# Chunk order, filler products and the order of the global term's products in a four-layer float32 kernel on eight cores

### What does this kernel compute?

```python
def layer0(A, P1, P3, gamma, beta):            # the chunked first layer
    A1 = einsum('noi,bint->bont', P1, A)
    A3 = einsum('noi,bin->bon', P3, A.mean(-1))
    x = relu(A1 + 0.1 * A3[..., None])
    mean, var = x.mean((0, 2, 3)), x.var((0, 2, 3))   # over the whole batch
    return (x - mean) * rsqrt(var + 1e-5) * gamma + beta

def layer3(x, ...):                            # the last layer
    q, ctx, gates = split(x @ Wf + bf)
    for l, k in enumerate((k0, k1, k2)):
        ctx = gelu(dwconv(ctx, k)); ctx_all += ctx * gates[..., l:l+1]
    ctx_global = gelu(mean(ctx, (1, 2)))
    ctx_all += ctx_global * gates[..., 3:]
    x_out = q * (ctx_all @ Wh + bh)
    return layernorm(x_out) @ Wp + bp

x = x + layer0(gn(x)); x = x + layer1(gn(x)); x = x + layer2(gn(x)); x = x + layer3(gn(x))
```

### What does the change do?

- 17 instead of 24 warm-up products ahead of the first sums.
- ScalarE: the squares of chunk 3 come before `copy_rows(0)`, and the mean squares of chunk 2 before `relu(0)`. TensorE: `means0(2)` before `add_rows(0)`, the second half of `sums0` of chunk 3 before `layer0(1)`.
- In chunks 6 and 7 `row_factors` comes before `layer0`.
- 7 fillers before and 8 after the batch norm's small product.
- 9 instead of 14 fillers ahead of the global term (with 3 more behind them, as before).
- The global term's four products are issued together, as the first into the banks of quarters 1 to 3, on four row groups of 32; the modulators' other products add to them.

```diff
--- before.py
+++ after.py
@@ -85,7 +85,7 @@
 
 BUSY = {(0, 0): (1, 3), (1, 0): (0, 3), (1, 1): (2, 3)}
 
-WARM = 24
+WARM = 17
 UNIT = {(job, s): u for job, s, u in JOBS}
 
 
@@ -436,10 +436,10 @@
             mean_squares(1)
             squares(2)
             deviations(1)
+            squares(3)
             copy_rows(0)
+            mean_squares(2)
             relu(0)
-            mean_squares(2)
-            squares(3)
             deviations(2)
             copy_rows(1)
             relu_squares(0)
@@ -1118,12 +1118,12 @@
             sums0(2, 0)
             sums0(2, 1)
             row_factors(0)
+            means0(2)
             add_rows(0)
             sums0(3, 0)
-            means0(2)
+            sums0(3, 1)
             layer0(1)
             constants(1)
-            sums0(3, 1)
             row_factors(1)
             means0(3)
             add_rows(1)
@@ -1131,8 +1131,12 @@
             sums0(4, 1)
             for ch in range(2, NCH):
                 constants(ch)
-                layer0(ch)
-                row_factors(ch)
+                if ch < NCH - 2:
+                    layer0(ch)
+                    row_factors(ch)
+                else:
+                    row_factors(ch)
+                    layer0(ch)
                 if ch + 2 < NCH:
                     means0(ch + 2)
                 add_rows(ch)
@@ -1144,8 +1148,14 @@
             pe.wait_ge(sem("cen_set"), 1)
             mm(ps[:, 0, 0:P], CEN[:, :], WPC[:, :])
             mm(ps[:, 1, 0:1], WT[:, WPI, :], BC[:, LB:LB + 1]).then_inc(sem("wpc_mm"), 1)
+            def keep_clock(bank, times):
+                for _ in range(times):
+                    mm(ps[:, bank, 0:2 * P], ident, WT[:, 0:2, :].rearrange("p a n -> p (a n)"))
+
+            keep_clock(3, 7)
             pe.wait_ge(sem("bnsum_ready"), 1)
             mm(ps[:, 2, 0:2], rowm, small[:, 0:2]).then_inc(sem("bn_mm"), 1)
+            keep_clock(3, 8)
             pe.wait_ge(sem("wpc_ready"), 1)
 
             def open_unit(job, s):
@@ -1342,7 +1352,7 @@
 
             pe.wait_ge(sem("conv_out1"), 4)
             pe.wait_ge(sem("conv_out2"), 2)
-            stay_busy(1, 14)
+            stay_busy(1, 9)
             pe.wait_ge(sem("lines_summed"), 1)
             stay_busy(1, 3)
             pe.wait_ge(sem("gmask_ready"), NS)
@@ -1351,10 +1361,13 @@
 
             def modulator(n):
                 pe.wait_ge(sem("zt_ready"), n + 1)
-                mm(ps[:, 4 + n, :], WT[:, WHA, :], columns(ZT[:, TOK * (n // 2):TOK * (n // 2 + 1)], n), True, False)
-                pe.wait_ge(sem("gwh_ready"), 1)
-                mm(ps[:, 4 + n, :], GWH[quarter[n], :], columns(GROW[quarter[n], :], n), False, True
-                   ).then_inc(sem("mod_mm"), 1)
+                z = columns(ZT[:, TOK * (n // 2):TOK * (n // 2 + 1)], n)
+                last = mm(ps[:, 4 + n, :], WT[:, WHA, :], z, n == 0, n > 0)
+                if n == 0:
+                    pe.wait_ge(sem("gwh_ready"), 1)
+                    for m in range(2 * NS):
+                        last = mm(ps[:, 4 + m, :], GWH[quarter[m], :], columns(GROW[quarter[m], :], m), m > 0, m == 0)
+                last.then_inc(sem("mod_mm"), 1)
 
             def centre(n):
                 pe.wait_ge(sem("xo_ready"), n + 1)
```

### Where does the old version spend its time?

One profiled execution on the slowest core, in us unless ns is written; L12 is line 12 of the kernel. 1 busy time (PEld: TensorE's weight loads), 2 busy tenths in 40 slices (PEclk: granted clock), 3 DMA queues, 4 the chain that ended last, 5 costly groups with the idle time before them and its releaser, 6 DMA issues.

```text
span 246.7 us, 6545 instructions; the slowest of 8 cores (241.6 to 246.7 us)
## 1 busy us (share of the span) xinstructions
PE 209.2 (85%) x2620; PEld 130.9 (53%) x2620; DVE 158.4 (64%) x266; ACT 135.0 (55%) x190; POOL 27.9 (11%) x25
## 2 busy tenths in 40 slices
PE   6998798969966329999998879888799989999991
PEld 6874444535544227236533436343399989983330
DVE  2158869994998455573187987856863367975133
ACT  2154579992876665585547410033799996131352
POOL 0000303363000000000000020002700000020033
PEclk9999999997999955899999999999999999999997
DMA  6985405695000000000029940000005950000013
GB/s 177 325 282 178 145 29 174 182 291 194 3 4 0 3 1 0 0 3 5 3 72 335 284 166 0 0 3 0 0 3 166 299 223 3 3 0 0 0 43 128
DMA packets 3772, 22.96 MB, mean 93 GB/s; under 512 B 544, under 2 KB 800, under 8 KB 2080
## 3 DMA queue, kind: packets, MB, share of 16 engines
q1 hardware_dynamic: 3744, 22.56, 28.8%
HBM read 21.51 MB, written 1.05 MB: 91 GB/s over the span
## 4 chain that ended last, share of the span: by engine, by line
PE 63%; ACT 11%; DVE 10%; issue 8%; DMA 5%; POOL 1%; DVEq 0%; ACTq 0%; POOLq 0%; SPq 0%
PE ps L1016 63%; DMA BANDS<-band 5%; ACT WORK L478 2%; ACT R L401 2%; ACT WORK L375 1%; ACT R L473 1%; DVE st L763 1%; POOL gm L341 1%; DVE WORK L789 1%; DVE WORK L923 1%; ACT JUNK L414 1%; ACT XBS L484 1%; DVE PAIRS L615 1%; DVE XBS L853 1%; DVE BANDS L929 1%
## 5 line engine op out<-in xcount | busy, mean ns | idle before, releaser
L1016 PE MATMUL ps<-WORK,WT 64*64 64x512 f32 (+1 forms) x256 | 44.0, 614 | 3.5 <-ACT WORK L478 2.1
L478 ACT ACTIVATE WORK<-ps,BC 128x1024 f32<-128x1024 f32 x24 | 26.1, 1113 | 22.6 <-PE ps L1016 22.6
L1016 PE MATMUL ps<-BANDS 128*64 128x128 f32 x576 | 34.6, 279 | 2.6 <-DVE BANDS L929 1.5
L1016 PEld LDWEIGHTS ps<-BANDS 128*64 128x64 f32 x576 | 33.6, 178 | 4.2 <-issue 4.2
L1016 PEld LDWEIGHTS ps<-WORK,WT 64*64 64x64 f32 (+1 forms) x256 | 13.3, 142 | 24.8 <-issue 24.5
L1016 PE MATMUL ps<-WORK,P 64*64 64x256 f32 x256 | 17.3, 411 | 4.2 <-ACT R L401 4.0
L552 ACT ACTIVATE BANDS<-ps 64x512 f32<-64x512 f32 x32 | 19.2, 599 | 0.3
L633 DVE TENSOR_TENSOR WORK<-WORK,R 128x2048 f32<-128x2048 f32 x8 | 18.3, 2285 | 1.6 <-ACT R L391 1.5
L1016 PE MATMUL ps<-WT,KC 128*128 128x256 f32 x68 | 18.2, 417 | 0.0
L665 DVE TENSOR_REDUCE CSUM<-WORK 128x32 f32<-128x2048 f32 x8 | 18.2, 2277 | 0.0
L1016 PE MATMUL ps<-WORK,SHARE 128*32 128x256 f32 x256 | 16.1, 383 | 0.6 <-ACT WORK L375 0.6
(11 more groups left out here) (151 smaller groups left out, 308.6 us busy)
## 6 DMA issues: line engine op xcount, KB each, us to landing
WORK<-xall SPq DMA_DIRECT2D x7, 1024.0 KB, 7.0
BANDS<-band SPq DMA_DIRECT2D x1, 3072.0 KB, 20.2
BANDS<-band SPq DMA_DIRECT2D x1, 2560.0 KB, 12.6
BANDS<-band SPq DMA_DIRECT2D x1, 2048.0 KB, 9.7
BANDS<-band SPq DMA_DIRECT2D x1, 1536.0 KB, 11.5
WT<-wmats SPq DMA_DIRECT2D x1, 1344.0 KB, 13.6
WORK<-xall SPq DMA_DIRECT2D x2, 512.0 KB, 5.5
XOWN<-xown SPq DMA_DIRECT2D x1, 1024.0 KB, 10.1
```

Of the source, the lines that this page charges most:

```text
L478: nc.scalar.activation(dst, unit(unit_of(job, s)), ACT.Silu, bias=BC[:, bias:bias + 1]).then_inc(out_of(job, s)[0], 1)
L1016: return nc.tensor.matmul(o, lhsT, rhs, start=start, stop=stop)
```

### What were the times without the change?

| what | value |
|---|---|
| time, 3 runs | 247.04, 248.0, 248.3 us; median 248.0 |
| the profiled execution's own time | 248.22 us |
| its span on the slowest core (core 3) | 246.7 us |
| spans of the 8 cores | 241.6 to 246.7 us |
| busy: PE, DVE, ACT, POOL | 209.2, 158.4, 135.0, 27.9 us |
| chain that ended last | PE 63%, ACT 11%, DVE 10%, issue 8%, DMA 5% |

### What was expected?

TensorE was taken to bound most first-layer chunks, one dependent chain the head, the end and the last layer, where all the change acts. Terms 1.3 + 0.1 + 1.0 + 0.6 + 1.0 + 3.2 = 7.2 us: 248.0 to 240.8, range 239.2 to 243.2.

### Faster or slower?

New time over old: 0.969, so faster.

The changed kernel takes 240.16 us (median of 4 runs, 239.39 to 243.23) against 247.88 us (4 runs, 247.04 to 248.3). The ratio is 0.969, interval 0.965 to 0.973: 7.7 us faster. The profiled execution took 240.29 us, its span is 238.7 us on the slowest core (core 7); the other cores have 234.5 to 238.6 us.

The account below looks back on a forecast made before the run.

Parts of the forecast that it names:

- The global term's products: Last layer: four global products, 1.05 us each in turn, together cost one slot on an unbroken TensorE; 3.2 us come off.
- The head: Start of the kernel: seven fewer warm-up products let the sums start 1.1 to 2.1 us earlier; counted as 1.3 us.
- The order of chunks 1 to 3: First layer: the new order moves waits about, but TensorE still stops for the same ReLU; 0.1 us.
- The order in chunks 6 and 7: Last two chunks: small row products and their copy leave the chain between big products and additions; 1.0 us.
- Between the blocks: Between the blocks: 15 fillers fit the gaps and hold full clock; normalisation and first dense products gain 0.6 us.
- The fillers before the mask: Last layer: 12 fillers instead of 17 end before the mask is ready; 1.0 us, capped at 0.5 to 1.3 by core.

### Why was the prediction right, and which of its steps were not?

The forecast was 240.8 us (239.2 to 243.2), 7.2 us faster; the kernel takes 240.16 us, 7.7 faster. The main cause is the grouping of the four K=32 products of the last layer, 3.33 us on every core. Next comes a stop of TensorE in chunk 4 that grew shorter, 2.8 us on the slowest core, which the sum did not hold, while one term that it held, 1.0 us for chunks 6 and 7, came to nothing.

**The global term's products: right.** The step said that four products of depth 32 overlap in one slot, since eight of 256 columns already took 1.15 us together, and that 3.2 us come off an unbroken TensorE. The four take 1.14 us together, one alone took 1.12. From the first of them to the end of the last addition every core took 20.76 us before and 17.43 after: 3.33 us. With the products put back in turn and all else kept, the stretch was 20.76 us again and the kernel took 244.45 us. The Trainium skill ("TensorEngine Tiling (Array Packing)", Key Properties) states that different tiles can execute weight loads and matmuls in parallel; the 1.14 us for four tiles of 32 x 128 agree.

**The head: mechanism right, and given back in part.** The step said that seven fewer warm-up products move the first sums by 1.1 to 2.1 us, and counted 1.3. The first sums start 1.35 us earlier by the median of the cores (10.38 to 9.03 us), and on six of eight cores the data now set them, not the warm-up. But on these six cores the sums of squares then wait for the squares, for 0.26 us, which was no step of the forecast, and the first main products start only 0.9 us earlier. The same seven products are worth more than that in time: with 24 of them the changed kernel took 245.86 us, a ratio of 0.988 to the kernel before instead of 0.969, or 4.6 us. With the 4.2 us that the ratio gives for the grouping this is more than the whole gain; the intervals of these ratios, 0.009 to 0.015 wide, leave room for it, and the stretches of the traces are the better measure of the parts.

**The order of chunks 1 to 3: nothing, as forecast.** It was counted as 0.1 us. Behind the first main products the first ReLU comes 1.2 us later than with the old order, and the second gains 1.0 (9.62 to 8.62 us between them); with the old order the kernel took 240.67 us, the same within the intervals.

**The order in chunks 6 and 7: wrong.** The step counted 1.0 us, because the row products and their copy leave the chain. They do, and the interval from chunk 6 to chunk 7 fell from 6.79 to 6.0 us. But in chunk 6 the row products now wait 2.4 to 2.6 us for VectorE's column sums, ahead of main products that could have run after 1.7, and the clock fell to half behind that wait on four of eight cores. Between the ReLUs of chunks 5 and 7 lie 13.58 us on the mean with either order, and with the old one, all else kept, the ratio is 0.969 as well. The prediction looked at what left the chain and not at when the input of the moved work is ready.

**Between the blocks: right.** 0.6 us were forecast from a steady clock, with 15 fillers that fit into the gaps around the batch norm's small product. They took 3.27 and 3.70 us and left 0.6 us of each gap free. The last ReLU to the first dense products takes 16.13 us instead of 16.71 on the slowest cores, and 0.6 less by the median too. Core 7 after, then core 3 before:

```profile
79.83 3.27 PE L1016 MATMUL ps<-WT,KC 128*128 128x256 f32 x14
...
83.68 0.35 PE L1016 MATMUL ps<-small,KC 128*128 128x2 f32 x2 [0.58 <-DVE small L741]
83.89 3.70 PE L1016 MATMUL ps<-WT,KC 128*128 128x256 f32 x16
```

```profile
84.00:88.00 4.00, 3.59 (x17) 2.83 (x16) 1.58 (x7) 2.21 (x4) 0.57 (x1) 1.00 0.01 2
```

```profile
87.00:91.00 4.00, 0.11 (x1) 0.02 (x1) 1.51 (x6) 2.11 (x4) 0.57 (x1) 0.50 0.01 2
```

Before, every core ran at half clock for 10 to 17 us here; after, two of eight (cores 6 and 7) still fell to half behind the next wait, at 92.6 and 93.3 us. No run took these fillers away alone, but the other changes ahead of this stretch were each taken back in a run (the seven warm-up products, the order of chunks 1 to 3, that of chunks 6 and 7), and it stayed at 16.12 to 16.15 us on every core, so the fillers are what is left. The Trainium skill ("TensorE: Matmul & The Clock Gate", What's actually happening) states that the clock is throttled by default and that activity releases it; this stretch agrees.

**The fillers before the mask: mechanism right, size right on the slowest core only.** 1.0 us was forecast, 0.5 to 1.3 by core. From the mask to the first product of the global term it was 2.2 to 3.3 us before and is 1.8 on every core: 0.6 us by the median, 1.4 on the slowest. Of what is left 1.28 us is the table load on ScalarE that the step named as the limit.

**What the sum did not hold: the stop in chunk 4, 2.8 us on the slowest core.** The trace of before had shown it ("issue", 1.88 us, and a granted clock of 0.84 and 0.59 behind it), and the prediction has no term for it, since it let all of the change act elsewhere. As far as the runs show, it is TensorE waiting for its own instructions. With the loads of x and weights that surround it issued 13 us later, the kernel before had no such stop on any core, at unchanged instructions of TensorE, which settles that the loads make it. The stop ends 2.2 to 3.3 us after a DMA packet of 16,384 bytes starts, in a queue that the page calls "instruction". That this packet holds TensorE's instructions is inferred: the 21 packets of this kind make 66 bytes for each of TensorE's 5,240 matmuls and weight loads; and with seven products less in the head, which are 14 matmuls and 14 weight loads, the stop falls 13 matmuls and 13 weight loads further on, inside chunk 4's main products instead of half through its constants. With the packet equally late this shorter stream of instructions is worth about 0.9 us. The rest of the 2.8 us is the half clock behind the stop (1.2 instead of 2.4 GHz), which the slowest core had before and not after. Where the packet came over 1 us late, the clock fell on 9 of 9 cores of the kernel before and on 2 of 13 with 17 warm-up products, but in the changed kernel with the longer stream on 1 of 2 only, so how much of this comes from the length is not shown. With 15 warm-up products and nine tiny ones, a stream as long as before that takes no more time in the head, the kernel took 244.04 us, of which chunk 4 explains 1.4 us on the slowest core; with the order of chunks 1 to 3 put back it stayed at 240.67 us. The Trainium skill ("Advanced Engine Details and Errata", ISA Cache) gives 16 KB as the line of the instruction cache, 256 instructions. The 16,384-byte packets agree with it.

**What stays open.** The packet itself also came later in the two traces of before (1.5 and 0.9 us behind the ReLU of chunk 3 by the median) than in the five variants of the changed kernel (0.1 to 0.5; 0.9 in the changed kernel itself); that the cores' loads collide less when their heads end at different times is only argued. Taking the stop in chunk 4 away by later loads gave no time, since the slowest core met another stop at 70 us; so what the shorter stop alone is worth in time is not measured. And the stream made longer by tiny products costs 3.9 us in time, of which 2.2 us on the slowest core lie between the first dense products and the mask: its clock was at half there from 118.9 to 122.3 us, behind a wait of 0.49 and a stop of 0.32 us, and no run shows what brings this.

So of the 8.0 us between the slowest cores of the two traces, 5.3 come from terms that were right (modulator 3.3, between the blocks 0.6, fillers before the mask 1.4; forecast 4.8). The head with chunks 1 to 3 gave 0.8 of its 1.4, and chunks 6 and 7 lost 0.6 where 1.0 was forecast. That the total came out so near the forecast is in part luck: the missed 2.8 us of chunk 4 made up for both.

### What carries over to other kernels?

Products of small depth that write different banks can be issued together on their row groups (here four took 1.14 us, one 1.12), and here the larger products of the same banks were added behind them instead of ahead; count them as one slot when a row of the same form in the trace already overlaps. A stop of TensorE marked "issue" while the DMA engines are full may be its own instruction stream: look which loads are issued around it, and count every filler ahead of it as instructions too, not only as time. Before moving small work ahead of large work, look when its input is ready, not only what leaves the chain.

### What did the runs show of the hardware that was not expected?

Adding 9 products that take no time in the head (and removing 2 that do) moved the ratio from 0.969 to 0.982.

Moving 2.9 MB of loads by 13 us took TensorE's stop near 54 us away on every core and made one of 1.48 us at 70 us on the slowest.

In the changed kernel the granted clock near 131 us was 0.81 on core 7, neither of the two levels, with the engine busy ahead of it; core 7:

```profile
125.00:130.00 5.00, 4.48 (x44) 1.49 (x36) 3.45 (x4) 3.55 (x4) 0.00 (x0) 1.00 1.03 341
131.00:137.00 6.00, 5.58 (x36) 2.56 (x32) 5.78 (x7) 2.69 (x3) 0.00 (x0) 0.81 1.06 313
```
